# Gate between the up and the down stage of a fused attention and feed-forward kernel replaced by one wait per load

## The diff under test

The semaphore `s_updone` is gone. SyncE issues the first four weight loads and the first hidden load before the last two hidden stores of the up stage; the first load of `wt` waits for the products of up unit 125, the hidden load for every `w2c` store and the first half of the `hid` stores, and three more weight loads for the products of unit 126. The second hidden load still waits for every `hid` store. VectorE makes the first pair sum of the down stage inside up unit 127, and in each group computes `de` ahead of the derived tile t. TensorE, ScalarE and GpSimd wait for the last use of each buffer that they overwrite. The SBUF layout is rearranged to match, `hc` is split into pieces, and `dc1`, `dc3`, `de` share the buffers of `c1`, `c3`, `ee`. At the start of the up stage one wait moves from GpSimd to ScalarE, because `c1` lies elsewhere.

```diff
...
+        w2l = [A(nc.sbuf_tensor("w2l0", [128, 2048], BF16)), None]
+        A(nc.sbuf_tensor("pad_u1", [128, 512], F32))
+        yc1c.append(A(nc.sbuf_tensor("yc1c6", [128, 8, 512], F16)))
+        wcmb[1] = A(nc.sbuf_tensor("wcmb1", [128, 5, 8 * 128], BF16))
         c1 = A(nc.sbuf_tensor("c1", [128, 512], F32))
...
+        wt = [A(nc.sbuf_tensor(f"wt{i}", [128, 32, 16, 16], BF16)) for i in range(3)]
+        hcp = A(nc.sbuf_tensor("hcp", [128, 2, 16 * 128], BF16))
+        with ExitStack() as SZX:
+            zx = [SZX.enter_context(nc.sbuf_tensor(f"zx{n}", [128, 2, 1024], F32)) for n in range(2)]
+        wt += [A(nc.sbuf_tensor(f"wt{i}", [128, 32, 16, 16], BF16)) for i in (3, 4, 5, 7, 6)]
+        wt[6], wt[7] = wt[7], wt[6]
...
+        dc1, dc3, de = c1, c3, ee
...
-            t.wait_ge(s_updone, 1)
...
                 t.wait_ge(s_hr[g % 2], 16 * (g // 2 + 1))
-                if g >= 2:
+                if g < 2:
+                    t.wait_ge(s_ca1, 127 + g)
+                    t.wait_ge(s_hst, 63 + g)
+                else:
                     t.wait_ge(s_dz, g - 1)
...
+                if q == 127:
+                    v.wait_ge(s_prod, 889)
+                    hc_pair(0)
                 v.wait_ge(s_prod, 7 * q + 7)
...
-            v.wait_ge(s_updone, 1)
-            hc_pair(0)
+            v.wait_ge(s_prod, 896)
...
+                v.wait_ge(s_dprod, 7 * g + 2)
+                v.wait_ge(s_dc3, g + 1)
+                if g == 0:
+                    v.wait_ge(s_ca1, 128)
+                v.tensor_tensor(de[:], dc3[:], bD[:], ALU.subtract).then_inc(s_de, 1)
                 if tau == 0:
                     derive_t(w)
-                v.wait_ge(s_dprod, 7 * g + 2)
-                v.wait_ge(s_dc3, g + 1)
-                v.tensor_tensor(de[:], dc3[:], bD[:], ALU.subtract).then_inc(s_de, 1)
...
                 s.wait_ge(s_prod, 7 * q + 1)
+                if q == 0:
+                    s.wait_ge(s_y1w[2], 16 * (z_round(13) + 1))
...
-            s.wait_ge(s_updone, 1)
+            s.wait_ge(s_e, 128)
+            s.wait_ge(s_cb2, 128)
...
-            g.wait_ge(s_y1w[2], 16 * (z_round(13) + 1))
+            g.wait_ge(s_wope, 62)
...
-            g.wait_ge(s_updone, 1)
+            for i in range(3):
+                g.wait_ge(s_y1w[i], 16 * (z_round(13 + (i + 1) % 3) + 1))
+            g.wait_ge(s_prod, 882)
             acc_load(0)
+            g.wait_ge(s_hst, 64)
             acc_load(1)
...
-            sp.wait_ge(s_w2st, 32 * 64)
-            sp.wait_ge(s_hid[0], 2048)
-            sp.wait_ge(s_hid[1], 2048).then_inc(s_updone, 1)
-            wt_load(0, "q2")
-            hr_load(0)
-            wt_load(0, "s1")
-            wt_load(0, "d2")
-            wt_load(0, "q1")
+            for i in range(32):
+                for tg in range(2):
+                    if 2 * i + 1 + tg >= 2:
+                        w2_store(2 * i + 1 + tg)
+                    if 2 * i + tg == 62:
+                        sp.wait_ge(s_prod, 882)
+                        sp.wait_ge(s_w2st, 1024)
+                        wt_load(0, "q2")
+                        sp.wait_ge(s_hid[0], 1024)
+                        sp.wait_ge(s_hid[1], 1024)
+                        sp.wait_ge(s_w2st, 2048)
+                        hr_load(0)
+                        sp.wait_ge(s_prod, 889)
+                        wt_load(0, "s1")
+                        wt_load(0, "d2")
+                        wt_load(0, "q1")
+                    sp.wait_ge(s_hst, 2 * i + tg + 1)
+                    for b in range(4):
+                        sp.dma_start(out=d_hid[i // 16, tg * 4:tg * 4 + 4, b, :, i % 16, :].rearrange("t p k -> p t k"),
+                                     in_=hst[tg][:, b, :].rearrange("p (t k) -> p t k", t=4)).then_inc(s_hid[tg], 16)
+
+            for i in range(2):
+                sp.wait_ge(s_hid[i], 2048)
             hr_load(1)
+            sp.wait_ge(s_prod, 896)
             wt_load(1, "q2")
```

More of the change, by code:

```diff
@@ L182, in build_nc @@
         ee = A(nc.sbuf_tensor("ee", [128, 512], F32))
[L183 to L186, removed]
         wraw = [None, A(nc.sbuf_tensor("wraw1", [128, 2, 16 * 128], BF16))]
@@ L216, in build_nc @@
                           "t": o["q1"], "e6": o["t"], "e7": o["e6"], "free": o["e7"]})
[L217 to L222, removed]
+        wt = [A(nc.sbuf_tensor(f"wt{i}", [128, 32, 16, 16], BF16)) for i in range(3)]
[4 more added lines that the diff above has]
+        wt[6], wt[7] = wt[7], wt[6]
+        A(nc.sbuf_tensor("pad_d0", [128, 2048], F32))
+        hc0 = A(nc.sbuf_tensor("hc0", [128, 16 * 128], BF16))
+        hc3 = A(nc.sbuf_tensor("hc3", [128, 16 * 128], BF16))
         hr = [A(nc.sbuf_tensor(f"hr{i}", [128, 4, 16 * 128], BF16)) for i in range(2)]
-        hc = A(nc.sbuf_tensor("hc", [128, 5, 16 * 128], BF16))
         acc = [A(nc.sbuf_tensor(f"acc{i}", [128, 2, 2, 512], F32)) for i in range(2)]
-        dc1 = A(nc.sbuf_tensor("dc1", [128, 512], F32))
-        dc3 = A(nc.sbuf_tensor("dc3", [128, 512], F32))
-        de = A(nc.sbuf_tensor("de", [128, 512], F32))
+        hc4 = A(nc.sbuf_tensor("hc4", [128, 16 * 128], BF16))
+        hc = [hc0[:], hcp[:, 0], hcp[:, 1], hc3[:], hc4[:]]
+        dc1, dc3, de = c1, c3, ee
         stat = A(nc.sbuf_tensor("stat", [128, 16, 4, 6], F32))
@@ L291, in build_nc @@
         s_hid = [sem(f"s_hid{i}") for i in range(2)]
-        s_updone = sem("s_updone")
         s_hr = [sem(f"s_hr{i}") for i in range(2)]
@@ L565, in _ @@
                 t.wait_ge(s_hc, 4 * g + 1)
-                dproduct(bD, hc[:, 2, :], wt[sl["s1"]], True, False)
+                dproduct(bD, hc[2], wt[sl["s1"]], True, False)
                 if tau == 0:
@@ L569, in _ @@
                 t.wait_ge(s_dc3, g + 1)
-                dproduct(bC, hc[:, 1, :], wt[sl["d2"]], False, True)
+                dproduct(bC, hc[1], wt[sl["d2"]], False, True)
                 if tau == 0:
@@ L577, in _ @@
                 t.wait_ge(s_hc, 4 * g + 2)
-                dproduct(bA, hc[:, 0, :], wt[sl["t"]], True, False)
+                dproduct(bA, hc[0], wt[sl["t"]], True, False)
                 if tau == 0:
@@ L581, in _ @@
                 t.wait_ge(s_hc, 4 * g + 3)
-                dproduct(bB, hc[:, 3, :], wt[sl["e6"]], True, True)
+                dproduct(bB, hc[3], wt[sl["e6"]], True, True)
                 if tau == 0:
@@ L586, in _ @@
                 t.wait_ge(s_dc1, g + 1)
-                dproduct(bA, hc[:, 4, :], wt[sl["e7"]], False, True)
+                dproduct(bA, hc[4], wt[sl["e7"]], False, True)
         @block.vector
@@ L797, in _, with derive_t, derive_e, hc_pair @@
             y_comb(1, 6, 0, 3).then_inc(s_ycomb, 1)
+            def derive_t(w):
+                sl = wslot[w]
+                v.wait_ge(s_wtl["s1"], 16 * (w + 1))
+                v.wait_ge(s_wtl["d2"], 16 * (w + 1))
+                if w >= 1:
+                    v.wait_ge(s_dprod, 56 * w - 3)
+                v.tensor_tensor(wt[sl["t"]][:], wt[sl["s1"]][:], wt[sl["d2"]][:],
+                                ALU.add).then_inc(s_wtd, 1)
+            def derive_e(w, which, src, n):
+                sl = wslot[w]
+                v.wait_ge(s_wtl[src], 16 * (w + 1))
+                v.wait_ge(s_wtd, 3 * w + 1)
+                v.tensor_tensor(wt[sl[which]][:], wt[sl["t"]][:], wt[sl[src]][:],
+                                ALU.add).then_inc(s_wtd, 1)
+            def hc_pair(g):
+                v.wait_ge(s_hr[g % 2], 16 * (g // 2 + 1))
+                if g >= 1:
+                    v.wait_ge(s_dprod, 7 * (g - 1) + 3)
+                h = hr[g % 2]
+                v.tensor_tensor(hcp[:], h[:, 0:2, :], h[:, 2:4, :], ALU.add).then_inc(s_hc, 1)
+            def hc_one(g, dst, a, b, op, idx):
+                if g >= 1:
+                    v.wait_ge(s_dprod, 7 * (g - 1) + idx)
+                h = hr[g % 2]
+                v.tensor_tensor(hc[dst], h[:, a, :], h[:, b, :], op).then_inc(s_hc, 1)
+            def stats(g, tok, blk):
+                tau, dp = g % 8, (0, 1, 1, 0)[g // 8]
+                tile = (tau // 4) * 8 + tau % 4 + 4 * tok
+                v.bn_stats(stat[:, tile, dp * 2 + blk, :], acc[g % 2][:, tok, blk, :]).then_inc(s_bn, 1)
             for q in range(128):
@@ L1315, in _ @@
                 sp.wait_ge(s_y1w[i], 16 * (z_round(13 + (i + 1) % 3) + 1))
[L1316 to L1323, removed]
             def wt_load(w, kind):
```

## The program it belongs to

```python
q = softmax(causal((x @ Ws) @ (x @ Wa).T / 16))
x = layernorm(x + (q @ x) @ Wo.T + bo)
h = silu(x @ W1.T) * (x @ W3.T)
h = fwht(h) / sqrt(8192)
x = layernorm(x + h @ W2.T)
```

## Where the time went without the edit

| what | value |
|---|---|
| median of 3 executions | 3316.53 us (3313.78 to 3365.48) |
| profiled execution: its own time | 3313.2 us |
| its span on the slowest core | 3311.7 us |
| spans of the 8 cores | 3286.7 to 3311.7 us |
| TensorE matmul busy | 3038.7 us, 92% |
| VectorE busy | 2043.5 us, 62% |
| ScalarE busy | 704.8 us, 21% |
| chain that ended last | TensorE 82%, DMA 7%, VectorE 5% |

### Profiler output for the unedited kernel

The page is one execution under the profiler, slowest core; times in us unless marked ns, Lnnn a source line. Parts: engine busy times, 40 slices in busy tenths (PEclk is TensorE's granted clock), DMA queues, the critical chain, the costliest instruction groups (busy, mean ns, idle before and its releaser), DMA issues.

```text
span 3311.7 us, 42021 instructions; the slowest of 8 cores (3286.7 to 3311.7 us)
## 1 busy us (share of the span) xinstructions
PE 3038.7 (92%) x14369; PEld 1396.1 (42%) x14560; DVE 2043.5 (62%) x3202; ACT 704.8 (21%) x1044; POOL 256.2 (8%) x367
## 2 busy tenths in 40 slices
PE   5999979998999999999999999999949989999897
PEld 2444434443444444444444444444424434444343
DVE  1323217656777777777777777777736555566664
ACT  1223203332222222222222222222200000000122
POOL 1000012310000000000000000000000000000111
PEclk8999989999999999999999999999979999999999
DMA  9961374445555454555545445555455485765785
GB/s 163 164 112 41 73 169 158 173 129 107 108 101 104 89 102 96 99 104 101 111 90 102 96 96 103 99 110 96 90 160 209 178 235 177 229 202 178 243 264 179
DMA packets 281632, 450.73 MB, mean 136 GB/s; under 512 B 144976, under 2 KB 210640, under 8 KB 264400
## 3 DMA queue, kind: packets, MB, share of 16 engines
q0 software_dynamic: 49968, 228.71, 34.9%
q1 hardware_dynamic: 231456, 219.32, 21.6%
HBM read 458.56 MB, written 134.22 MB: 179 GB/s over the span
## 4 chain that ended last, share of the span: by engine, by line
PE 82%; DMA 7%; DVE 5%; issue 3%; ACT 2%; POOL 0%; DVEq 0%; SPq 0%; another core or an unknown queue 0%; ACTq 0%; POOLq 0%
PE up0d L487 7%; PE up0a L487 7%; PE up0c L487 7%; PE up1c L487 6%; PE up1a L487 6%; PE up1d L487 5%; PE up0a L547 4%; PE up1c L547 3%; PE up0b L487 3%; PE up1b L487 3%; PE up1d L547 3%; PE up0d L547 3%; DMA wt<-w2c 3%; PE up1a L547 3%; PE up0c L547 3%
## 5 line engine op out<-in xcount | busy, mean ns | idle before, releaser
L487 PE MATMUL up0a<-yc,wcmb 128*128 128x512 f16 x1024 | 241.7, 379 | 77.6 <-DVE wcmb L757 50.3
L731 DVE TENSOR_TENSOR w2y<-w2x 128x1024 bf16<-128x1024 bf16 x372 | 254.0, 683 | 0.0
L487 PE MATMUL up1a<-yc1c,wcmb 128*128 128x512 f16 x1024 | 241.9, 379 | 2.1 <-DVE yc1c L711 2.1
L487 PEld LDWEIGHTS up0a<-yc,wcmb 128*128 128x128 bf16 x1024 | 95.7, 97 | 212.8 <-issue 106.4
L835 DVE TENSOR_TENSOR ee<-ee,up0d 128x512 f32<-128x512 f32 x64 | 44.0, 688 | 207.5 <-ACT silu L1093 117.9
L731 DVE TENSOR_TENSOR w2x<-w2y 128x1024 bf16<-128x1024 bf16 x248 | 164.9, 685 | 6.5
L487 PEld LDWEIGHTS up1a<-yc1c,wcmb 128*128 128x128 bf16 x1024 | 100.1, 98 | 123.1 <-issue 2.5
L1039 ACT ACTIVATE w2x<-up0b 128x512 bf16<-128x512 f32 x124 | 73.8, 595 | 364.3 <-remote 352.9
L1039 ACT ACTIVATE w2x<-up1b 128x512 bf16<-128x512 f32 x124 | 73.7, 595 | 347.0 <-remote 347.0
L547 PE MATMUL up0a<-wt,hc 128*128 128x512 bf16 x512 | 124.5, 399 | 19.1 <-DVE wt L874 19.1
L808 DVE TENSOR_TENSOR ee<-c,up0d 128x512 f32<-128x512 f32 x64 | 44.0, 688 | 147.6 <-PE up0d L487 146.0
(11 more groups left out here) (216 smaller groups left out, 5324.4 us busy)
## 6 DMA issues: line engine op xcount, KB each, us to landing
hr<-hid SPq DMA_DIRECT2D x32, 2048.0 KB, 9.5
wraw<-w1tp POOLq DMA_DIRECT2D x32, 1024.0 KB, 10.9
wraw<-w3tp POOLq DMA_DIRECT2D x32, 1024.0 KB, 9.7
hid<-hst SPq DMA_DIRECT2D x256, 128.0 KB, 2.9
wt<-w2c SPq DMA_DIRECT2D x16, 2048.0 KB, 24.0
w2l<-w2s POOLq DMA_DIRECT2D x62, 512.0 KB, 8.7
w2c<-w2o SPq DMA_DIRECT2D x124, 256.0 KB, 9.0
zz<-acc POOLq DMA_DIRECT2D x48, 512.0 KB, 4.1
```

What stands on the lines that cost most here:

```text
L487: mm = t.matmul(bank[:], wt[:, k * 128:(k + 1) * 128], yc[tg][ysel][:, k, :], start=(first and k == 0), stop=(last and k == 7), skip_group ...
L731: v.tensor_tensor(dst[:, :, n % 2, :], src[:, :, 0, :], src[:, :, 1, :], ALU.add if n % 2 == 0 else ALU.subtract).then_inc(s_w2dve, 1)
```

## Expected

Loads behind the gate were taken to bound the kernel where the change acts. The first down group ends near 2473 against 2508.58: 36 us gained, 15 given back; 3316.5 - 36 = 3280 us, 8 in 10 from 3264 to 3298.

## On the chip

Change in run time: -0.41%.

| comparison | kernel before | changed kernel | ratio (95% interval) |
|---|---|---|---|
| first, 21 executions each | median 3316.19 us | median 3312.15 us | 0.9959 (0.9941 to 0.9978) |
| second, another chip, in turns | median 3322.45 us (11) | median 3325.59 us (6) | 0.9921 (0.9902 to 0.9939) |

In the second comparison half of the changed kernel's executions were disturbed (a whole die at a lower clock); the ratios leave such executions out, the medians do not. So the change made the kernel faster, by 0.4% or 14 us in the first comparison and by 0.8% or 26 us in the second, both under the 36 us that were forecast. The 15 executions of the changed kernel that the first ratio rests on have a median of 3294.02 us. The profiled execution of the first comparison took 3308.5 us, with a span of 3307.0 us on its slowest core (core 6).

What follows compares the result with a forecast made beforehand.

Steps and rivals of the forecast that it cites:

- The idle gap: Between up and down stages: first hidden block lands near 2430 us, so TensorE goes on without its 37.5 us idle.
- The train of loads behind it: Start of down stage: s1, d2, q1 land near 2436, 2442, 2448 us, last hidden stores about 2451, second hidden block 2460.
- From that block to e7: First down group: VectorE's pair sum precedes e7; 8.2 us from that sum, e7's product starts near 2469, ends near 2473.
- The strongest other way: No gain: second hidden load takes 27 us, first down group ends near 2491, up stage's start held up 17 us: 3317 us.

Runs made afterwards that it cites:

- run 6: Not a run label: a verb with a time, in "it had run 6 us too", said of e7's product before the change.
- run 150: Not a run label: a verb with a time, in "two cores had run 150 us of the attention stage", at a granted clock of 0.80.

## Looking back

### Why the prediction was wrong

The prediction said 3280 us, 36 us gained; 14 us came in the first comparison and 26 in a second on another chip. The direction and the mechanism were right and the size was off: the step that failed is the price of the train of loads behind the opened gate, which was put too low, so that the first down group took 49 us instead of 40.

**The idle gap.** The prediction said that the first hidden block would be there when the up products end, and that all 37.5 us of idle would go. Measured: 36.2 us went, from 37.7 to 1.5 (mean of the later-ending core of each pair). This step held, by less than was said: on the slowest core the block came 0.2 us after the up products and not 3 us ahead of them, because its load took 13.0 us and not 9.5.

**The train of loads behind it.** The prediction had the three weight tiles s1, d2 and q1 land 3, 9 and 15 us after the up products, the last hidden stores at 18 and the second hidden block at 27. On the slowest core they were there at 6.2, 12.8, 20.2, 25.2 and 34.8. The train began 3 us late, its spacing per load was 7 us rather than 6, and after it the stores took 5 us rather than 3. They did queue behind the loads, as was said (the first two took 28.5 us to land), and SyncE stood 23.3 us in the issue of the third, so that the last four came out only then. This is the term that was mis-sized: 7.5 us too early for the second block. The load of that block itself took its 9.5 us.

**From that block to e7.** The prediction said that VectorE would make the pair sum of the second block ahead of e7, the last of the derived weight tiles, and that e7's product, the group's last, would start 8.2 us after the block. Measured: 2497.96 - 2489.78 = 8.2 us. The product itself then ran 6.2 us, where the prediction allowed it 4: TensorE had idled for 12.5 us, and the granted clock over the product was 0.55, near the lower of its two levels (1.2 of 2.4 GHz). Before the change it had run 6 us too, so those 2 us could have been read. So the first down group took 49.3 us, not the 40 that the prediction gave it; before the change it had taken 38.4. The chain that the prediction drew was the one that bound; its early links and its last one were too short.

**The main cause of what was measured.** The change takes 36 us of idle away, and the first down group gives back 11 of them, because e7 stands behind a sum that needs a block which is loaded only after the last hidden stores have landed. With that one sum moved behind e7 and nothing else changed, the group took 35.8 us, the kernel median 3284.55 us, a ratio of 0.9902 (0.9873 to 0.9931): 12.1 us from the end of the up products to the end of the kernel hung on the order of two instructions, with the loads as late as ever. Issuing the last stores from ScalarE, on a queue of its own, changed nothing: the first down group took 49.9 us, and ScalarE stood in the issue 22.6 us instead.

**The groups with new weights.** The down stage has three more groups that begin a new set of weights, and the prediction left them out. The last two of them took 32.5 and 35.2 us on the later-ending cores, 67.7 together, against 64.9 and 65.0 in two profiled executions of the kernel before: some 3 us. With the derived tile t ahead of `de` again in these groups, as before the change, those cores took 854.6 us from the up products to the end, against 853.2: the new order is not what costs there. What does is not shown.

**The rest of the miss.** From the end of the up products to the end of the kernel the later-ending cores gained 22.5 us, 13 less than the 35.6 that the prediction's steps add up to: 9 of them in the first group, 3 in the groups with new weights, 1 in the gap. Of the 15 executions that count in the first comparison, 7 were about 20 us longer than the other 8. In the one that was profiled, two cores had run 150 us of the attention stage at a granted clock of 0.80 instead of 0.95 to 0.97, ahead of the part of the kernel where the gate stood. Without those 7 the changed kernel lies at 3293 us and the gain is 22 us; 7 in 15 of 20 us are 9 us, which leaves about the 14 us that were measured. A repeat with no such execution gave 26. Whether that first share of 7 in 15 was chance is not settled: the kernel before showed a pair of cores that much longer in one execution only, in which its other die was slower still.

**The strongest other way** in the prediction, no gain at all because the second block takes as long as loads behind the gate did and the start of the up stage is held up, did not come about. The block did come late, 7.5 us of the 18 feared, and six of the eight cores began the up stage at 727.1 to 732.7 us, against 724.7 to 730.5 before; in the repeats all eight began at 725.5 to 733.4 us with the change and at 727.7 to 736.9 without.

### What to carry to other kernels

When a gate between stages is opened, look at what each in-order engine does next, not only at the first loads: an early instruction that waits for a late load holds up everything behind it, and here one sum for the next group cost 12 us until it stood behind the last work of the current one. Price a train of loads from rows in which the same loads run together with the stores they will meet, here 7 us a piece and 25 us until the last store, not from a median over the whole run.

### What was not expected of the hardware

A small store that is issued behind large loads lands late, whichever queue it is on: stores of 128 KB, the last eight of which had landed within 3.6 us before the change, took 28.5 us behind 8 MB of loads from the same queue and 27.5 us from another engine's. Its issue is not always short either: 0.4 to 1.6 us for each of those eight before the change, up to 23.3 us behind the loads, and 22.6 us for four of them on the other engine's queue. What holds an issue back there is not shown; the engine that issues is blocked for that time. And a pair of cores can run at a granted clock of 0.80 for 150 us while its neighbours on the die hold 0.95: a matmul of 128x512 took 436 ns on core 6 from 104 to 196 us, and 379 ns at full clock on core 0. In the one profiled execution that had it, the up stage of that pair began 18 us after the mean of the other six cores.
